# TensorE's program in two turns of a loop, the first of which jumps over the work

### What does this kernel compute?

```python
def _multihot_emb(idx_int, W):
    x = idx_int.astype(jnp.float32)
    emb = jnp.einsum('bv,ev->be', x, W)
    return emb / jnp.sum(x, axis=1, keepdims=True)
rate_emb = emb_rate[rate_idx]                          # 2048 of 6 x 64
genre_emb = _multihot_emb(genre_idx, W_genre)          # 2048 x 25
director_emb = _multihot_emb(director_idx, W_director) # 2048 x 2186
actors_emb = _multihot_emb(actors_idx, W_actor)        # 2048 x 8030
feats = jnp.concatenate((rate_emb, genre_emb, director_emb, actors_emb), axis=1)
return jnp.einsum('bf,ef->be', feats, W_lin) + b_lin   # 2048 x 64
```

### What does the change do?

TensorE's program, up to the verdict, is put into a loop of two turns. In turn 0 the head is jumped over, the round loop runs once, and each of its four block groups is jumped over; in turn 1 everything runs as before, with four rounds. No matmul, wait or increment is changed, other engines are untouched. The waits and matmuls between the lines shown are only indented.

```diff
-            pe.wait_ge(small_landed, 16)
-            nc.tensor.matmul(spare[0][0:RATES, 0, 0:E], emb_t, lin_rate, start=True, stop=True).then_inc(table_mm, 1)
...
-            with pe.Fori(0, ROUNDS) as i:
-                for b in range(ROUND_BLOCKS):
-                    q = i * ROUND_BLOCKS + b
-                    dg_q, acts_q = dg[b % 2], acts[b % 2]
...
+            with pe.Fori(0, 2) as turn:
+                with pe.If(turn == 1):
+                    pe.wait_ge(small_landed, 16)
+                    nc.tensor.matmul(spare[0][0:RATES, 0, 0:E], emb_t, lin_rate, start=True, stop=True).then_inc(table_mm, 1)
...
+                    pe.wait_ge(tail_landed, 16)
+                    pe.wait_ge(constants, 2)
+
+                with pe.Fori(0, turn * (ROUNDS - 1) + 1) as i:
+                    for b in range(ROUND_BLOCKS):
+                        with pe.If(turn == 1):
+                            q = i * ROUND_BLOCKS + b
+                            dg_q, acts_q = dg[b % 2], acts[b % 2]
...
+                                last.then_inc(act_mm if s == SLABS - 1 else used, 1)
 
             for i in range(4):
                 pe.wait_ge(excess, i + 1)
```

More of the change, by code:

```diff
@@ L523, in _ @@
-            pe.wait_ge(tail_landed, 16)
-            pe.wait_ge(constants, 2)
-            with pe.Fori(0, ROUNDS) as i:
-                for b in range(ROUND_BLOCKS):
-                    q = i * ROUND_BLOCKS + b
-                    dg_q, acts_q = dg[b % 2], acts[b % 2]
[L530 to L564, removed]
@@ new lines, in _ @@
+            with pe.Fori(0, 2) as turn:
+                with pe.If(turn == 1):
+                    pe.wait_ge(small_landed, 16)
+                    nc.tensor.matmul(spare[0][0:RATES, 0, 0:E], emb_t, lin_rate, start=True, stop=True).then_inc(table_mm, 1)
+                    pe.wait_ge(identity_ready, 1)
+                    pe.wait_ge(hots_ready, 1)
+                    for q in range(NB):
+                        at = q % HOT_BANKS
+                        last = nc.tensor.matmul(hot_banks[q // HOT_BANKS][:, at * P:(at + 1) * P], hots[:, q, :], identity[:, :],
+                                                start=True, stop=True)
+                    last.then_inc(hots_mm, 1)
+                    pe.wait_ge(blocks_ready, 2)
+                    pe.wait_ge(w_landed[0], 16)
+                    for i, (lo, hi) in enumerate(GROUPS):
+                        if i >= BANKS:
+                            pe.wait_ge(rest_done, i - BANKS + 1)
+                        if i == 0:
+                            pe.wait_ge(table_ready, 1)
+                        if i >= 2:
+                            pe.wait_ge(onehot_ready, min(i - 1, HOT_BANKS))
+                        for pair in range(lo // 2, hi // 2):
+                            if pair == W_FIRST:
+                                pe.wait_ge(onehot_ready, HOT_BANKS)
+                                for t in range(NB):
+                                    last = nc.tensor.matmul(rates_ps[:, t, :], onehot[:, t * P:(t + 1) * P], rate_table, start=True, stop=True)
+                                last.then_inc(rate_mm, 1)
+                                pe.wait_ge(w_landed[1], 16)
+                            at = 2 * pair - lo
+                            block_of = DIR_DIR if pair < W_FIRST else ACT_GEN if pair == PAIRS - 1 else ACT_ACT
+                            last = nc.tensor.matmul(product_banks[i % BANKS][:, at:at + 2, :].rearrange("p s e -> p (s e)"), w32[:, pair, :],
+                                                    lin_block[:, block_of, :], start=True, stop=True)
+                        last.then_inc(product_mm, 1)
+                    pe.wait_ge(tail_landed, 16)
[5 more added lines that the diff above has]
+                            dg_q, acts_q = dg[b % 2], acts[b % 2]
+                            if b == 0:
+                                pe.wait_ge(rest_done, BANKS)
+                                pe.wait_ge(lo_done, 1)
+                            pe.wait_ge(dg_merged, DG_AHEAD - 2 + 2 * q)
+                            mm(dg_q, 0, tail_bf[:, bass.ds(q * P, P)], W_DIRTAIL, True, rows=slice(0, 1))
+                            for s in range(SLABS):
+                                slot = b * SLABS + s
+                                for j in range(SLAB):
+                                    c = s * SLAB + j
+                                    entries = ring[:, slot, j * P:(j + 1) * P]
+                                    if c == 0 and b >= ROUND_BLOCKS - 2:
+                                        pe.wait_ge(begin[b - (ROUND_BLOCKS - 2)], i + 1)
+                                    elif c == 0 or b == ROUND_BLOCKS - 2 and c == SLAB or b == ROUND_BLOCKS - 1 and c == SLAB + LAST_PARTS[-1][0]:
+                                        pe.wait_ge(landed[b], 16 * i + 16)
+                                    if b == ROUND_BLOCKS - 1:
+                                        if c == HALF:
+                                            pe.wait_ge(half_in, i + 2)
+                                        for part in parts_in:
+                                            if SLAB + LAST_PARTS[part][0] == c:
+                                                pe.wait_ge(parts_in[part], i + 2)
+                                    if b == 0 and (c == 0 or (c + W_STREAM) % GROUP == 0):
+                                        pe.wait_ge(lo_done, (c + W_STREAM) // GROUP + 1)
+                                    if c < SHARED:
+                                        mm(dg_q, 0, entries, c + W_STREAM)
+                                    elif c == SHARED:
+                                        if b == 0:
+                                            pe.wait_ge(lo_done, len(GROUPS))
+                                        mm(dg_q, 0, ring[UPPER:P, slot, j * P:(j + 1) * P], W_DIRTAIL, rows=slice(UPPER, P))
+                                        mm(dg_q, 1, entries, W_GENRE).then_inc(dg_mm, 1)
+                                        pe.wait_ge(act_merged, ACT_AHEAD - 1 + q)
+                                        mm(acts_q, 0, entries, c + W_STREAM, True)
+                                    else:
+                                        last = mm(acts_q, 0, entries, c + W_STREAM)
+                                last.then_inc(act_mm if s == SLABS - 1 else used, 1)
```

### Where does the old version spend its time?

The page is one execution under the profiler, slowest core; times in us unless marked ns, Lnnn a source line. Parts: engine busy times, 40 slices in busy tenths (PEclk is TensorE's granted clock), DMA queues, the critical chain, the costliest instruction groups (busy, mean ns, idle before and its releaser), DMA issues. The chain is left out here.

```text
span 209.6 us, 3520 instructions
## 1 busy us (share of the span) xinstructions
PE 157.7 (75%) x1484; PEld 141.6 (68%) x1484; DVE 138.5 (66%) x198; ACT 20.4 (10%) x38; POOL 13.2 (6%) x29
## 2 busy tenths in 40 slices
PE   0795595799999394987949195864939587599973
PEld 0485594699999383876939185754938477499972
DVE  2611189999999591937649192765829285599994
ACT  2060287200000000000000000000000000000043
POOL 6000000000110101010010101010110500000000
PEclk9996589699999878596999979997996969789999
DMA  7999999999999999999999999999999898999991
GB/s 209 275 288 263 247 203 231 207 210 224 207 230 207 230 203 234 195 242 195 231 203 234 199 219 219 215 224 207 231 199 238 191 246 191 209 215 207 212 239 35
DMA packets 4070, 45.42 MB, mean 217 GB/s; under 512 B 608, under 2 KB 992, under 8 KB 1888
## 3 DMA queue, kind: packets, MB, share of 16 engines
q0 software_dynamic: 3344, 41.95, 94.2%
q1 hardware_dynamic: 720, 3.39, 4.3%
HBM read 86.76 MB, written 0.52 MB: 416 GB/s over the span
## 5 line engine op out<-in xcount | busy, mean ns | idle before, releaser
L402 DVE TENSOR_TENSOR seen<-seen,ring 128x2560 uint32<-128x2560 uint32 x30 | 84.7, 2822 | 43.6 <-DMA ring<-x_stream 43.1
L489 PE MATMUL acts<-w_parts,ring 128*128 128x193 bf16 x1008 | 94.6, 255 | 1.8 <-SPq L200 1.7
L489 PEld LDWEIGHTS acts<-w_parts,ring 128*128 128x128 bf16 x1008 | 90.8, 101 | 3.5 <-SPq L200 2.3
L489 PE MATMUL dirgen<-w_parts,ring 128*128 128x193 bf16 (+1 forms) x304 | 41.1, 292 | 36.9 <-DMA ring<-x_stream 20.2
L489 PEld LDWEIGHTS dirgen<-w_parts,ring 128*128 128x128 bf16 (+1 forms) x304 | 31.1, 113 | 45.9 <-DMA ring<-x_stream 21.2
L291 ACT ACTIVATE junk<-ring,minus_one 128x1536 bf16<-128x1536 uint16 (+1 forms) x2 | 2.3, 1148 | 163.1 <-DMA ring<-x_stream 163.1
L226 POOL DMA_DIRECT2D ring<-x_stream x14 | 7.6, 546 | 132.0 <-DVE seen L402 84.9
L519 PE MATMUL acts<-lin_block,w 128*128 128x128 f32 x26 | 5.2, 352 | 4.5 <-DMA w<-w_pairs 4.5
L364 DVE TENSOR_REDUCE sums_dg<-dirgen 128x128 f32<-128x384 f32 x16 | 8.6, 537 | 0.0
L351 DVE TENSOR_TENSOR w_rest<-acts,w_parts 128x512 f32<-128x512 f32 (+1 forms) x4 | 2.4, 592 | 9.1 <-ACT w_parts L278 8.8
L519 PEld LDWEIGHTS acts<-lin_block,w 128*128 128x128 f32 x26 | 4.7, 264 | 4.7 <-DMA w<-w_pairs 4.7
(11 more groups left out here) (58 smaller groups left out, 69.5 us busy)
## 6 DMA issues: line engine op xcount, KB each, us to landing
ring<-x_stream POOLq DMA_DIRECT2D x14, 2560.0 KB, 38.6
ring<-x_stream POOLq DMA_DIRECT2D x2, 1280.0 KB, 38.0
w<-w_pairs SPq DMA_DIRECT2D x1, 2048.0 KB, 21.3
ring<-x_stream POOLq DMA_DIRECT2D x2, 640.0 KB, 34.8
ring<-x_stream POOLq DMA_DIRECT2D x2, 384.0 KB, 35.7
w<-w_pairs SPq DMA_DIRECT2D x1, 576.0 KB, 3.7
out<-out_sb SPq DMA_DIRECT2D x1, 480.0 KB, 6.0
ring<-x_stream POOLq DMA_DIRECT2D x1, 256.0 KB, 37.6
```

Source lines behind the costliest of these rows:

```text
L402: nc.vector.tensor_tensor(seen[:, :], seen[:, :], ring[:, n % RING, :].bitcast(U32), ALU.bitwise_or).then_inc(checked, 1)
L489: return nc.tensor.matmul(region[:, t, 0:MOVING], entries, w_parts[rows, slot, 0:MOVING], start=start, stop=False, skip_group_check=True)
```

### How long did it take before?

| | |
|---|---|
| time, median of 3 | 211.40 us (211.35 to 211.59) |
| profiled execution, its own time | 211.41 us |
| span in the profile | 209.6 us |
| TensorE matmuls busy | 157.7 us (75%), 1484 instructions |
| VectorE busy | 138.5 us (66%) |
| ScalarE, GpSimd busy | 20.4 us, 13.2 us |
| moved by DMA | 45.42 MB, 217 GB/s on average |

### Faster or slower?

Change in run time: +1.5%.

The changed kernel takes 214.38 us (median of 5, 214.20 to 215.04) against 211.40 us before: ratio 1.0148, 95% interval 1.0130 to 1.0166. It is slower by 2.98 us; the span grows by 2.9 us, from 209.6 to 212.5 us.

The account below looks back on a forecast made before the run. The prediction took the DMA of the multi-hot matrix to bound the kernel. With the jumps inside the slack and the tests hidden, its terms summed to 0 us, perhaps 0.2 either way: 211.4 us, range 210.7 to 212.8.

Parts of the forecast that it names:

- the stream bounds the kernel, and a late head costs only if the stream gets a gap: Whole kernel: DMA of the multi-hot matrix takes 12.08 us per block, TensorE about 9; a late head delays only the first reload.
- the jumps make the head about 15 us late (four fetches of 5.03 us): First turn: four code fetches one after another, each as slow as the small load, end near 20 us, 15 us late.
- 17 us can be lost before the gap: After TensorE's first matmul at 5.03 us: 12.5 us plus 4.52 us, about 17 us, lost before the stream has a gap.
- One part: TensorE's head: the engine idles 4.52 us for the second half of the weights, counted as slack.
- The other part: First reload: issued at 46.84 us, its block can't begin to move before 59.33 us, so 12.5 us of slack.
- the comparison of these two sizes: Start of the kernel: four fetches make TensorE 15 us late, inside the 17 us that can be lost.
- early code gives nothing back: Code fetches pulled forward into the first turn: no matmul waited for code before, so having it early gains nothing.
- the tests and loop ends hide: Second turn: a test hides in later blocks' 2 to 4.5 us waits, near the end in 0.56 us before the last parts.
- The way to a slower time that the prediction named: First turn: four fetches queue behind the stream, about 7 us each; TensorE starts at 28 us, 6 beyond slack, about 217 us.

### Why was the prediction wrong?

The main cause: in the first turn three taken jumps stall TensorE for code, 5.89 to 6.26 us each, and make its head 17.61 us late (22.64 instead of 5.03 us). So the first reload of the ring is issued at 58.48 instead of 46.84 us, when the queue of loads has run out: the fifth block's first packet starts at 59.72 instead of 57.54 us, and in a kernel bound by that stream the loss stays to the end. With the head made late by other means (a chain of copies on ScalarE that TensorE waits for), and no jumps, the kernel before took 214.58 us, against 214.38 us for the change.

- **That the stream bounds the kernel, and a late head costs only if the stream gets a gap: right.** With the head of the kernel before made late by 11.8 us, and its first reload at 52.82 us, the time was 211.73 us, within the interval of no change (ratio 0.9999 to 1.0025). Behind the gap of the changed kernel two successive blocks start 12.13 us apart, against 12.08 us before.
- **That the jumps make the head about 15 us late (four fetches of 5.03 us): mis-sized.** It was 17.61 us: three of the four branches over block groups stalled for 6.23, 5.89 and 6.26 us, and the second of the four, which waited for no code, took 0.22 us. The 5.03 us at which small landed stood in for a fetch; that is a moment counted from the start of the span (from its issue the load took 3.7 us), of one transfer issued beside the first block, while these fetches come when the stream is full. With every load held back until the jumps were over, the same branches took 2.96 to 3.19 us.
- **That 17 us can be lost before the gap: mis-sized too.** One part was too small: the waits of the head took up 5.97 us (17.61 late at the start, 11.64 at the reload), and not 4.52, mostly because a wait of 1.16 us for VectorE's `hots` went too. The other part, 12.5 us between the old reload and the point at which the stream runs dry, was too large. That point was taken as 59.33 us, when the four blocks ahead are through. In the kernel before the last of their packets does end at 58.98 us, but the fifth block's first packet starts at 57.54 us already, on an engine that was through, and from the issue of the late reload to its first packet 1.24 us passed. So the reload had to be issued by about 56.3 us, an estimate from these two numbers, which leaves 9.5 us. The head could be late by 9.5 + 6.0 = 15.5 us, and it was late by 17.6.
- **The step that failed is the comparison of these two sizes,** 15 us late inside 17 us of slack; measured, it is 17.6 us against about 15.5. Either error alone would have done little: 17.6 us against a slack of 17 makes 0.6 us, about 212.0 us and within the range, and 15 us would have fitted into 15.5.
- **That early code gives nothing back: borne out.** No matmul before the change waited for code; the four packets were only moved forward, from 19.31 to 68.39 us to 6.78 to 26.22 us.
- **That the tests and loop ends hide: right.** Each test took 0.07 us, and with one jump over everything in the first turn, and all tests and loop ends of the second kept, the kernel took 211.64 us (ratio 0.9996, 0.9983 to 1.0009).
- **The way to a slower time that the prediction named** was this mechanism, with 7 us for each of four fetches and 217 us. Three of about 6 us gave 214.38. The margin of 2 us (15 of 17) that spoke against it was the difference of two estimates, each off by about 2 us. The range, up to 212.8 us, had no room for that.

The Trainium skill, page "Runtime: NRT & Kernel Launch", section "Instruction fetch mechanics", says that a taken branch to code outside the fetched window must wait for a DMA fetch of the target's page before the engine goes on. This trace agrees: 5.89 to 6.26 us for a branch with a code packet inside it, 0.22 us for the one without.

### What carries over to other kernels?

A jump to code that the engine hasn't loaded is a DMA in series with everything behind it, and under a running stream its packet waits first (3.6 to 3.9 us here, about half a microsecond without the stream). Three short "touches" of code made the head 17.6 us late although no instruction had waited for code. An engine off the critical path has a finite slack: count it to the moment at which the first DMA engines run out of queued packets, not to the last landing, less the time from issue to first packet, and compare it with the lateness before moving work there. When lateness and slack come out within 2 us of each other, forecast a loss as likely as none.

### What did the runs show of the hardware?

- A branch to code not yet fetched stalled TensorE for 2.96 to 3.19 us with the DMA engines otherwise idle, and for 5.89 to 6.26 us under the stream; a far branch over the whole program took 6.83 us. The difference lies ahead of the code packet: it started 0.45 to 0.62 us after its branch without other loads, and 3.57 to 3.92 us after it under the stream. Taken branches without that stall took 0.22 and 0.36 us, and a test that falls through 0.07 us.
- Of the ring's four blocks the last packet ended at 58.98 us in the kernel before, but the first packet of the next block had started at 57.54 us: the DMA engines came to the end of that work up to 1.4 us apart. From the issue of a load onto idle engines to its first packet 1.24 us passed.
- The round loop passes four times over its four block groups, yet the whole run has 4 code packets with 0.07 MB on the instruction queue, before and after. What has been fetched stays: in the second turn the jumped-over groups were run without a new stall, and no code packet came after 26.22 us (after 68.39 us in the kernel before).
